# A LayerNorm begun earlier inside a matmul stage, and activations loaded ahead of weights

## What was changed

The pool queue waits for the first three x blocks before it issues the first three weights. In the fc stage, `mean_adds` go from pairs 7 to 10 to pairs 3 to 6, the first fold from pair 11 to 7, `center` from 13 to 11, `square_adds` from 14 to 12, the second fold from 21 to 19, and `normalize` from 25 to 26; `ln_sum` 0 goes from block 24 to 22 and `ln_sum` 1 from block 44 to 50; on ScalarE the squares start at block 24 in place of 28 and the root comes at block 51 in place of 47.

```diff
@@ pool_program
+            for j in range(3):
+                gp.wait_ge(l_x[j], 16)
             for m in range(3):
                 weights(m)
@@ tensor_program
-                    if fb == 24 and t + 1 < NT:
+                    if fb == 22 and t + 1 < NT:
                         ln_sum(t + 1, 0)
-                    if fb == 44 and t + 1 < NT:
+                    if fb == 50 and t + 1 < NT:
                         ln_sum(t + 1, 1)
@@ vector_program
-                        if 7 <= p < 11:
-                            mean_adds(t + 1, p - 7)
-                        if p == 11:
+                        if 3 <= p < 7:
+                            mean_adds(t + 1, p - 3)
+                        if p == 7:
                             fold(2 * t + 2)
-                        if 13 <= p < 17:
-                            center(t + 1, p - 13)
-                        if 14 <= p < 22:
-                            square_adds(t + 1, p - 14)
-                        if p == 21:
+                        if 11 <= p < 15:
+                            center(t + 1, p - 11)
+                        if 12 <= p < 20:
+                            square_adds(t + 1, p - 12)
+                        if p == 19:
                             fold(2 * t + 3)
-                        if 25 <= p < 29:
-                            normalize(t + 1, p - 25)
+                        if 26 <= p < 30:
+                            normalize(t + 1, p - 26)
@@ scalar_program
-                    if t + 1 < NT and fb in (28, 30, 32, 34, 36, 38, 40, 42):
-                        ln_square(t + 1, (fb - 28) // 2)
-                    if t + 1 < NT and fb == 47:
+                    if t + 1 < NT and fb in (24, 26, 28, 30, 32, 34, 36, 38):
+                        ln_square(t + 1, (fb - 24) // 2)
+                    if t + 1 < NT and fb == 51:
                         ln_root(t + 1)
```

## The program it belongs to

```python
def _L0_attn_ref(x, Wq, Wk, Wv, Wo):
    q, k, v = x @ Wq.T, x @ Wk.T, x @ Wv.T            # einsum
    kvt = jnp.cumsum(k * v, axis=-2) * (sqrt(D) / seq)
    return (q * kvt) @ Wo.T
...
def ternarize_weights(w):
    gamma = jnp.mean(jnp.abs(w))
    return jnp.sign(jnp.round(w / (gamma + EPS))) * gamma
def bitlinear(x, w):
    xn = layer_norm(x)                                # then absmax_quant(xn), ternary w
    ...
    return jnp.einsum('bsd,od->bso', x_hat, w_hat)
...
x = x + _L0_attn_ref(_layernorm(x), Wq, Wk, Wv, Wo)    # x: [8, 4096, 2048]
h = gelu(bitlinear(_layernorm(x), w_fc))               # w_fc: [8192, 2048]
x = x + bitlinear(h, w_proj)                           # w_proj: [2048, 8192]
```

## The kernel as it stood

| | |
|---|---|
| time, median of 3 runs | 5677.33 us (5675.06 to 5698.15) |
| profiled execution, its time | 5691.75 us |
| profiled execution, span of the slowest core | 5690.2 us |
| spans of the 8 cores | 5637.3 to 5690.2 us |
| granted TensorE clock, share of full speed, by core | 0.976 to 0.987 |
| TensorE busy | 5455.3 us (96%) |
| VectorE busy | 2385.5 us (42%) |
| ScalarE busy | 1111.2 us (20%) |
| DMA rate in the first of 40 slices | 174 GB/s |
| first weights wk, wv, wq, issue to landing | 18.7, 34.2, 49.8 us |
| DVE wait for the hidden sums at the beginning of a tile (acca, L845) | 184.4 us over 7 tiles |

### Its profile

One profiled execution on the slowest core, in us unless ns is written; L12 is line 12 of the kernel. 1 busy time (PEld: TensorE's weight loads), 2 busy tenths in 40 slices (PEclk: granted clock), 3 DMA queues, 4 the chain that ended last, 5 costly groups with the idle time before them and its releaser, 6 DMA issues.

```text
span 5690.2 us, 63899 instructions; the slowest of 8 cores (5637.3 to 5690.2 us)
## 1 busy us (share of the span) xinstructions
PE 5455.3 (96%) x25172; PEld 2468.7 (43%) x25172; DVE 2385.5 (42%) x2450; ACT 1111.2 (20%) x1327; POOL 212.2 (4%) x388
## 2 busy tenths in 40 slices
PE   4999999999999999999898998999999999999999
PEld 2444444444444444444343443444444444444444
DVE  3552235655412454654867776874111111111111
ACT  1433210000000055554433333331000000000000
POOL 0000000000000000000000000000000000000000
PEclk9889999999999999999999999999999999999999
DMA  6769557586756487675564645557255354344341
GB/s 174 239 216 245 184 140 207 184 211 197 206 187 235 153 277 239 210 248 199 187 203 156 213 158 193 181 194 230 103 187 175 118 181 174 118 175 153 134 157 60
DMA packets 150359, 1052.82 MB, mean 185 GB/s; under 512 B 17840, under 2 KB 17968, under 8 KB 48688
## 3 DMA queue, kind: packets, MB, share of 16 engines
q1 hardware_dynamic: 102960, 809.64, 43.4%
q0 software_dynamic: 47104, 239.10, 13.1%
HBM read 876.71 MB, written 205.52 MB: 190 GB/s over the span
## 4 chain that ended last, share of the span: by engine, by line
PE 84%; DVE 7%; DMA 4%; issue 3%; ACT 1%; DVEq 0%; SPq 0%; ACTq 0%; POOL 0%; POOLq 0%
PE pa L481 52%; PE pa L566 31%; DMA p0in<-wfc 2%; DVE p0out L661 1%; DMA xtok<-x 1%; DVE accb L853 1%; DVE acca L850 1%; DVE p0a L656 1%; DMA vhT<-vh_d 1%; DVE stA L616 1%; PE ps L476 1%; PE ps L589 0%; DVE lnacc L724 0%; DVE cacc L674 0%; DMA wfc<-p0out 0%
## 5 line engine op out<-in xcount | busy, mean ns | idle before, releaser
L481 PE MATMUL pa<-xq,ws 128*128 128x512 f16 x8192 | 1784.6, 381 | 0.0
L566 PE MATMUL pa<-hp,ws 128*128 128x512 bf16 x8192 | 1770.1, 379 | 0.0
L481 PE MATMUL pa<-xnT,wA 128*128 128x512 f16 x6144 | 1388.6, 390 | 31.7 <-DVE kvp L786 23.3
L481 PEld LDWEIGHTS pa<-xq,ws 128*128 128x128 fp8e4 x8192 | 805.2, 98 | 988.7 <-issue 34.8
L566 PEld LDWEIGHTS pa<-hp,ws 128*128 128x128 fp8e4 x8192 | 801.9, 98 | 967.6 <-issue 2.3
L481 PEld LDWEIGHTS pa<-xnT,wA 128*128 128x128 bf16 x6144 | 612.8, 100 | 792.6 <-issue 199.1
L901 DVE SCALAR_TENSOR_TENSOR up<-hrowc,csum,pa 128x512 f32<-128x512 f32 x128 | 95.6, 747 | 1452.6 <-PE pa L566 1350.5
L1002 ACT ACTIVATE hs<-pa,gm 128x512 bf16<-128x512 f32 x512 | 345.8, 683 | 783.5 <-PE pa L481 783.2
L850 DVE TENSOR_TENSOR acca<-acca,hs 128x1024 f32<-128x1024 f32 x240 | 293.3, 1222 | 409.6 <-ACT hs L1002 406.0
L481 PE MATMUL pa<-vhT,wA 128*128 128x512 bf16 x2048 | 445.0, 380 | 5.1 <-DMA vhT<-vh_d 5.1
L661 DVE SCALAR_TENSOR_TENSOR p0out<-p0in,gm,p0a 128x2048 fp8e4<-128x2048 f32 x128 | 301.0, 2351 | 35.7 <-DVE p0a L656 22.1
(11 more groups left out here) (78 smaller groups left out, 1387.6 us busy)
## 6 DMA issues: line engine op xcount, KB each, us to landing
p0in<-wfc SPq DMA_DIRECT2D x128, 1024.0 KB, 13.6
ws<-wfc SPq DMA_DIRECT2D x128, 1024.0 KB, 6.3
p0in<-wpj SPq DMA_DIRECT2D x128, 1024.0 KB, 7.4
ws<-wpj SPq DMA_DIRECT2D x128, 1024.0 KB, 4.9
h_d<-hs POOLq DMA_DIRECT2D x128, 512.0 KB, 8.5
hp<-h_d SPq DMA_DIRECT2D x32, 2048.0 KB, 14.5
xnT<-xn_d SPq DMA_DIRECT2D x24, 2048.0 KB, 12.7
xtok<-x SPq DMA_DIRECT2D x32, 1024.0 KB, 6.3
```

The costliest lines, as they stand in the source:

```text
L481: ins = pe.matmul(bank[n % 6][:, :], lhs(d), rhs(d), start=(d == 0), stop=(d == nk - 1))
L566: ins = pe.matmul(bank[(640 + n) % 6][:, :], blk(ws[w % 6], f, 128), blk(hp[p % 6], f % 16), start=(f == 0), stop=(f == NF - 1))
```

## Measured

Faster: a run takes 2.5% less time than it did.

The changed kernel takes 0.9745 of the time before, with a 95% interval of 0.9706 to 0.9785; on the 5676.19 us of before (the median of six executions) that is 5531 us. Its best execution took 5518.88 us.

A forecast was written before the change was run, and what follows sets the result against it. The prediction took TensorE, busy for 96% of the span, to bound the kernel, so only its waits could be won. 5677 - 100 (fc waits) - 25 (start) = 5552, plus some 8 for new waits: 5560 us, range 5535 to 5600.

The forecast's parts named there:

- the fc waits: fc stage: TensorE stops at the LayerNorm sums, 107.5 us over 15 waits; earlier folds would be ready in time.
- I take off 95 to 105 us: fc stage: the saving predicted from the 107.5 us that TensorE waits at the LayerNorm sums.
- 25 us gained: Start: x loaded before the weights, products from about 48 us, some given back waiting for blocks 4 and 5.
- some 8 us for new waits: Whole kernel: an allowance of some 8 us added to the sum of 5552 us for waits the change creates.
- The strongest way to lose: Tile changes: later normalization ends VectorE 20 us late at each of 7, early x gains nothing; about 5715 us; slower 0.02.

## Review

### Why the prediction was off, and what of it was right

The forecast was 5560 us, between 5535 and 5600; the measured ratio gives 5531 us, below that. The direction and the mechanism were right; two terms of the sum were mis-sized, in opposite directions.

**The main cause.** The time fell because TensorE no longer stops in the fc stage for LayerNorm 2's partition sums. With the LayerNorm's places in the fc stage moved and the weights not held back, cores at their full granted clock spanned 5513.7 us in the mean, against 5639.3 before and 5507.3 with both parts of the change. On core 0 the fc stage fell by 122.8 us: 102.2 us of it is idle time (105.7 us in 14 waits for a fold before, 3.5 us in 3 waits for a Gelu after), the rest mostly matmuls that had run at a lower clock behind the waits.

**The sizing of the fc waits held.** The step was: the mean's fold would be ready 40 to 45 us after VectorE begins a tile's sums, before TensorE has finished block 22. In a late tile it began 45.1 us after that and ended 2.3 us before TensorE wanted it; before the change it began 74.3 us after, and TensorE waited 20.06 us. The forecast took off 95 to 105 us; 102.2 us of idleness went.

**The step that failed: "I take off 95 to 105 us" counted only the idle time.** Its premise was that, with TensorE busy for 96% of the span, only its waits can be won; but part of the busy time was a cost of the waits. In the trace before, a wait also lowered the granted clock: 1.00 before the 20.06 us wait, 0.50 (1.2 of 2.4 GHz) in the 3.9 us after it. The sum that was waited for took 2.05 us in place of 1.02 (8 times, 8.2 us), and the groups behind it took 70.2 to 71.3 us per 320 matmuls and 97.9 to 98.6 per 448, in place of 69.23 and 96.86 (10.6 us in all): 18.8 us on core 0 in the four late tiles. It can be seen in the trace before, where on core 0 the very same sums take 1.10 us in the early tiles, behind waits of 2.1 us and less. That idleness does it was shown by filling these waits of the kernel before with 68 to 88 (first wait) and 34 (second wait) spare matmuls: with the same delay and more work, cores at full clock spanned 16.5 us less, the clock stayed at 1.00, and sums and groups ran at their full rate. The Trainium skill, page TensorE: Matmul & The Clock Gate, section "Part 1: The HAM clock gate", says that an idle array falls back to half clock; the trace agrees, with 0.50 granted after the wait.

**The start was worth less: "25 us gained" measured 6 to 10.** With only the weights held back until three x blocks are there, cores at full clock spanned 9.6 us less than before; added to the fc part the same edit gave 6.4 us. The projections did begin earlier, by 21.6 us on core 0 (54.15 in place of 75.72), and the forecast had named the reason why some is given back, but took too little for it: TensorE then waited 14.18 us for the fifth x block, and by the last transposes of the first step the lead was 6.8 us. The fourth block's statistics began at 40.55 us, after VectorE had stood idle for 21.36 us, as its load ran beside the weights. With the second weight issued only after the fourth x block and the third after the sixth, the wait for the fifth block fell to 5.08 us and the cores spanned another 19.3 us less, of which 13.8 can be seen at the last transposes of the first step (96.89 in place of 110.71 us). The Trainium skill, page DMA: Bandwidth & Descriptors, section "Queues, rings and completion order", says that a DMA engine takes its queues in turn, packet by packet; this fits the fourth x block, whose load took 22.2 us beside three weights and 17.0 us beside one.

**The "some 8 us for new waits" were 3.5 us.** TensorE waits for a Gelu 3 times. Ahead of these Gelus ScalarE had waited for VectorE, twice for the variance row of the hidden layer (14.20 and 10.27 us) and once for centered x (14.24 us).

**The strongest way to lose did not come, but it was near.** It was that normalization, one pair later, would be late at the tile changes. In the seventh tile its last pass ended at 3488.7 us; the next tile's first product, 144 matmuls before the hidden sums at 3523.95, began at about 3492.8 (worked out at 69.23 / 320 us a matmul): 4 us to spare, and no tile waited.

Put together: the forecast took 100 us off for the fc waits and 25 for the start and added 8 for new waits, 117 us less in all. The fc stage fell by 122.8 us on core 0, the new waits included, and the start gave 6 to 10. That these errors partly cancel is luck. Cores at full clock spanned 132.0 us less, which off the forecast's 5677 us would be 5545. The ratio of whole times gives about 145 us less, with an interval of 122 to 167 us; the best executions of the two kernels, 5650.41 us (in the later series) and 5518.88 us, lie 131.5 us apart. What the other 13 us of the ratio are is open: no run shows it.

### What to carry to other kernels

When a wait of the engine that bounds the kernel is priced, look at the instructions right behind it too: if the same instruction takes 2.05 us there and 1.02 elsewhere, the wait costs more than its idle time. Before a consumer is moved later, count the work that the producer has queued between the two, from the point at which it is really free to begin (here 31 us into the tile), not from the block number. And loading one input first helps only as long as the next loads that are needed do not fall behind those that are not: order the whole list by when each is used.

### What the runs showed of the hardware that was not expected

Each of the eight waits of 6.03 to 20.06 us in the late tiles of core 0 was followed by a loss of 2.0 to 3.1 us at the lower clock, and the longer waits did not lose more: 3.1 us behind 15.87 and 2.5 us behind 20.06. Of the waits of 2.08 us in the early tiles of all eight cores, ten in 24 lost some 1.8 us behind them and the others at most 0.1. Filling the long waits with 446 extra matmuls shortened the mean span of cores at full clock by 16.5 us; in whole times no gain was shown (best executions 5655.32 and 5650.41 us).
